# Per-head stacking inside on-chip memory, biases loaded as rows, and a separate piece order for each group

## The diff under test

Groups 1 to 3 are restacked straight from `prep` to `kst` and `qst`, by six transfers of 64 KB for each head; each head has a semaphore, and the first score product of a head waits for its own six. The scratch tensor is gone. The transfers of a group are issued by head, and the loads of x and context for groups 2 and 3 and the small loads stand behind all of group 1's. The three bias vectors are loaded as 28 rows of 128 elements, transposed by TensorE in a new piece (`biasT`, slot 44) and halved and copied by VectorE there. The slots of the other pieces are given for each group on its own.

```diff
@@ -54,14 +55,20 @@
 SHIFT = 5
 PRESUM = 1
 
-TAIL = (2, 0, 2, 5, 8, 10, 4, 7, 13, 14, 16, 18, 20, 21)
-LAST_TAIL = (1, 0, 5, 0, 2, 2, 5, 6, 7, 7, 9, 10, 10, 12)
-VALS = 2
-STAT1, PREP1 = 2, 3
-STACKS = (0, 2, 7, 8)
-SMALL, ZERO, DERIVE = 32, 68, 73
-SPLITS = (49, 54, 55, 57, 61, 65)
-UP_FILL = (78, 79, 80, 85)
+TAILS = ((1, 0, 3, 5, 9, 12, 3, 7, 10, 14, 16, 17, 19, 20),
+         (2, 0, 2, 4, 9, 11, 4, 7, 13, 14, 18, 20, 23, 23),
+         (0, 3, 2, 5, 6, 9, 2, 9, 12, 14, 21, 22, 22, 22),
+         (5, 1, 5, 2, 2, 7, 5, 6, 7, 12, 13, 14, 15, 22))
+VALS_AT = (1, 18, 38, 54)
+STAT_AT = (19, 25)
+PREP_AT = (1, 22, 32)
+STACKS = (28, 4, 5, 6)
+SMALL = 30
+BIAS = 44
+ZERO = 72
+DERIVE = 81
+SPLITS = (50, 54, 55, 60, 61, 65)
+UP_FILL = (78, 86, 85, 79)
 
 
 def plan():
@@ -85,19 +92,18 @@
             slots[NC * h + LAG + c + PRESUM].append(("presum", h, c))
     for g in range(G):
         last = per_group * (g + 1) - NC + LAG + NC
-        steps = zip(TAIL if g < G - 1 else LAST_TAIL, tail(g))
+        steps = zip(TAILS[g], tail(g))
         for at, piece in steps:
             slots[last + at].append(piece)
-        slots[per_group * g + VALS].append(("vals", g))
+        slots[VALS_AT[g]].append(("vals", g))
+        if g > 1:
+            slots[STAT_AT[g - 2]].insert(0, ("stat1", g))
         if g > 0:
-            at = per_group * (g - 1)
-            if g > 1:
-                slots[at + STAT1].insert(0, ("stat1", g))
-            slots[at + PREP1].insert(0, ("prep", g))
+            slots[PREP_AT[g - 1]].insert(0, ("prep", g))
     slots[0][:0] = [("stat1", 0), ("prep", 0), ("stack", 0), ("init",), ("stat1", 1)]
     for j in range(1, HG):
         slots[STACKS[j]].insert(0, ("stack", j))
-    for at, kind in ((SMALL, "small"), (ZERO, "zero"), (DERIVE, "derive")):
+    for at, kind in ((SMALL, "small"), (BIAS, "biasT"), (ZERO, "zero"), (DERIVE, "derive")):
         slots[at].append((kind,))
     for u, n in enumerate(SPLITS):
         slots[n].append(("split", u))
@@ -127,7 +133,7 @@
     return seq
 
 
-MISC = ("shift", "vals", "denT", "denB", "norm2", "route1", "route2", "route3")
+MISC = ("biasT", "shift", "vals", "denT", "denB", "norm2", "route1", "route2", "route3")
...
-            for g in range(1, G):
-
-                for w in (KH, KL, QH, QL):
-                    if w == KH:
-                        sp.wait_ge(k_rdy, g)
-                    elif w == QH:
-                        sp.wait_ge(q_rdy, g)
-                    sp.dma_start(scratch[g, w], prep[g % 2][:, w, :].bitcast(F32)).then_inc(scr[g], 16)
-                sp.wait_ge(scr[g], 64)
+            def restack(g, j):
+
+                h, src = HG * g + j, prep[g % 2]
+                rows = slice(HR * j, HR * j + HR)
+                if j == 0:
+                    sp.wait_ge(k_rdy, g)
                 if g >= 2:
-
-                    sp.wait_ge(t_full, (g - 1) * HG * NC)
-                for q, (k_src, q_src) in enumerate(blocks):
-                    to = slice(HR * q, HR * q + HR)
-                    sp.dma_start(kst[g % 2][to].bitcast(F32),
-                                 scratch[g, k_src].rearrange("(j r) d -> r j d", j=HG)).then_inc(stk[g], 16)
-                    sp.dma_start(qst[g % 2][to].bitcast(F32),
-                                 scratch[g, q_src].rearrange("(j r) d -> r j d", j=HG)).then_inc(stk[g], 16)
-                if g == 1:
-                    for later in range(2, G):
-                        load_rows(later)
-                    for j, src in enumerate((g_xattn, g_ffn)):
-                        sp.dma_start(gates[:, j:j + 1], src.rearrange("(a b) -> a b", a=1).to_broadcast((P, 1)))\
-                            .then_inc(ld_small, 16)
-                    for dst, src in ((bias_g, bgate), (bias_u, bup)):
-                        sp.dma_start(dst[:], src.rearrange("n (c p) -> p (n c)", p=P),
-                                     allow_slow_non_contiguous=True).then_inc(ld_small, 16)
-                    sp.dma_start(bias_s[:], bs_up.rearrange("(c p) -> p c", p=P),
-                                 allow_slow_non_contiguous=True).then_inc(ld_small, 16)
-                    sp.dma_start(bd_raw[0:NR, :], bdown).then_inc(ld_small, 16)
-                    for r in (NR, NR + 1):
-                        sp.dma_start(bd_raw[r:r + 1, :], bs_down.rearrange("(a n) -> a n", a=1)).then_inc(ld_small, 16)
-                    sp.dma_start(brt[:], bg.rearrange("(e a) -> e a", a=1)).then_inc(ld_small, 16)
-                    sp.dma_start(wrt_raw[:], Wg.rearrange("(k p) e -> p k e", p=P)).then_inc(ld_small, 16)
-                elif g == 2:
-                    sp.dma_start(sup_raw[:], Ws_up.rearrange("(k p) h -> p k h", p=P)).then_inc(ld_sup, 16)
-                    load_expert(0)
+                    sp.wait_ge(t_full, (h - 2 * HG + 1) * NC)
+                for q, (k_src, _) in enumerate(blocks):
+                    sp.dma_start(kst[g % 2][HR * q:HR * q + HR, j, :].bitcast(F32), src[rows, k_src, :].bitcast(F32))\
+                        .then_inc(stk[h], 16)
+                if j == 0:
+                    sp.wait_ge(q_rdy, g)
+                for q, (_, q_src) in enumerate(blocks):
+                    sp.dma_start(qst[g % 2][HR * q:HR * q + HR, j, :].bitcast(F32), src[rows, q_src, :].bitcast(F32))\
+                        .then_inc(stk[h], 16)
+
+            for j in range(HG):
+                restack(1, j)
+            for later in range(2, G):
+                load_rows(later)
+            for j, src in enumerate((g_xattn, g_ffn)):
+                sp.dma_start(gates[:, j:j + 1], src.rearrange("(a b) -> a b", a=1).to_broadcast((P, 1)))\
+                    .then_inc(ld_small, 16)
+            sp.dma_start(bias_rows[0:NRC, :], bgate.rearrange("n (c p) -> (n c) p", p=P)).then_inc(ld_small, 16)
+            sp.dma_start(bias_rows[NRC:2 * NRC, :], bup.rearrange("n (c p) -> (n c) p", p=P)).then_inc(ld_small, 16)
+            sp.dma_start(bias_rows[2 * NRC:NBIAS, :], bs_up.rearrange("(c p) -> c p", p=P)).then_inc(ld_small, 16)
+            sp.dma_start(bd_raw[0:NR, :], bdown).then_inc(ld_small, 16)
+            for r in (NR, NR + 1):
+                sp.dma_start(bd_raw[r:r + 1, :], bs_down.rearrange("(a n) -> a n", a=1)).then_inc(ld_small, 16)
+            sp.dma_start(brt[:], bg.rearrange("(e a) -> e a", a=1)).then_inc(ld_small, 16)
+            sp.dma_start(wrt_raw[:], Wg.rearrange("(k p) e -> p k e", p=P)).then_inc(ld_small, 16)
+            for j in range(HG):
+                restack(2, j)
+            sp.dma_start(sup_raw[:], Ws_up.rearrange("(k p) h -> p k h", p=P)).then_inc(ld_sup, 16)
+            load_expert(0)
+            for j in range(HG):
+                restack(3, j)
 
...
                     elif g == 3:
-                        act.wait_ge(scr[1], 64)
+                        for j in range(HG):
+                            act.wait_ge(stk[HG + j], 96)
...
                     elif W_RING[u] >= PREP[1]:
-                        act.wait_ge(scr[G - 1], 64)
+                        for j in range(HG):
+                            act.wait_ge(stk[HG * (G - 1) + j], 96)
...
                         .then_inc(derived, 1)
+                elif kind == "biasT":
+                    n, b, _u = misc[piece]
+                    dve.wait_ge(m_full, n + 1)
+                    v.tensor_scalar(bias_half[:], ps_m[b][:, 0:NBIAS], 0.5, None, ALU.mult)
+                    v.tensor_copy(bias[:], ps_m[b][:, 0:NBIAS]).then_inc(m_free[b], 1)
...
                     if g == 0 and c == 0:
                         pe.wait_ge(stk0[j], N_ENGINE[j])
                         pe.wait_ge(stk_dma[j], 16 * N_DMA[j])
-                    elif j == 0 and c == 0:
-                        pe.wait_ge(stk[g], 96)
+                    elif c == 0:
+                        pe.wait_ge(stk[h], 96)
                     wait(pe, nm_rdy, h * NC + c - 1)
...
+                elif kind == "biasT":
+                    to = m_bank(piece)
+                    pe.wait_ge(ld_small, N_SMALL * 16)
+                    nc.tensor.transpose(to[:, 0:NBIAS], bias_rows[:], ident[0:NBIAS, 0:NBIAS]).then_inc(m_full, 1)
```

More of the change, by code:

```diff
@@ L41 @@
 EPS = 1e-5
+NBIAS = 2 * NRC + NSC
 STACK = 3 * HR
@@ L156, in build @@
     o_rows = out.rearrange("b s d -> (b s) d")
-    scratch = nc.dram_tensor("scratch", [G, 4, P, D], F32, kind="Internal").ap()
     order = Order()
@@ L216, in build @@
         mv2, ve2, rs2 = sb("mv2", [P, 2]), sb("ve2", [P, 1]), sb("rs2", [P, 1])
-        bias_g, bias_u, bias_s = sb("bias_g", [P, NRC]), sb("bias_u", [P, NRC]), sb("bias_s", [P, NSC])
-        bg_h, bs_h = sb("bg_h", [P, NRC]), sb("bs_h", [P, NSC])
+        bias_rows = sb("bias_rows", [NBIAS, P])
+        bias, bias_half = sb("bias", [P, NBIAS]), sb("bias_half", [P, NBIAS])
+        bias_g, bias_u = bias[:, 0:NRC], bias[:, NRC:2 * NRC]
+        bg_h, bs_h = bias_half[:, 0:NRC], bias_half[:, 2 * NRC:NBIAS]
         brt = sb("brt", [NE, 1])
@@ L252, in build @@
```

(7 more changed lines are left out.)

## The program it belongs to

```
qh, kh, vh = heads of layernorm(x), ctx, ctx        # each head 32 x 512
qk = einsum('bdm,bdn->bmn', qh, kh) / sqrt(32)
x  = x + tanh(g_xattn) * einsum('bmn,bcn->bcm', softmax(qk), vh)
y  = layernorm(x)
gate = y @ Wg + bg                                   # 8 experts, 6 of them routed, 2 shared
w    = softmax of the top 6 of gate
h    = silu(y @ Wgate + bgate) * (y @ Wup + bup)     # per routed expert, width 256
out  = sum over experts of w * (h @ Wdown + bdown) + silu(y @ Ws_up + bs_up) @ Ws_down + bs_down
x    = x + tanh(g_ffn) * out
```

## Baseline

| | value |
|---|---|
| time, median of 3 runs (lowest to highest) | 244.35 us (241.65 to 244.68) |
| profiled execution: time; span of its slowest core (core 6) | 245.03 us; 243.2 us |
| TensorE (PE) busy, whole span | 213.9 us, 88% |
| VectorE (DVE), ScalarE (ACT), GpSimd (POOL) busy | 117.3, 109.8, 136.3 us |
| TensorE busy from 8 to 21, 21 to 40, 40 to 60, 60 to 80, 80 to 100 us | 11.56, 11.98, 17.78, 17.78, 18.88 us |
| TensorE busy from 120 to 180 and 180 to 240 us | 58.39, 59.96 us |
| score product's wait for the reads from scratch | 9.1 us in 3 waits |
| issue to landing, median: `arena<-scratch` 256 KB, `scratch<-arena` 256 KB, `arena<-arena` 64 KB | 5.5, 2.4, 2.0 us |

### Profiler output for the unedited kernel

The page is one execution under the profiler, slowest core; times in us unless marked ns, Lnnn a source line. Parts: engine busy times, 40 slices in busy tenths (PEclk is TensorE's granted clock), DMA queues, the critical chain, the costliest instruction groups (busy, mean ns, idle before and its releaser), DMA issues. The chain is left out here.

```text
span 243.2 us, 3278 instructions; the slowest of 8 cores (236.0 to 243.2 us)
## 1 busy us (share of the span) xinstructions
PE 213.9 (88%) x1166; PEld 150.2 (62%) x1166; DVE 117.3 (48%) x206; ACT 109.8 (45%) x192; POOL 136.3 (56%) x124
## 2 busy tenths in 40 slices
PE   0588189988969999779999899999999999999994
PEld 0345153444435544338696688888888888888883
DVE  3887094768733883254349427413431342134314
ACT  5778076657635878611446233432333333243100
POOL 4227075849646699900264956676556756665320
PEclk9999769999995999999999999999999999999999
DMA  6459645998470000718999000000000000000004
GB/s 153 117 187 224 203 38 193 203 323 294 111 152 0 3 0 0 228 37 259 280 332 320 22 0 0 3 0 0 0 0 3 0 0 0 3 0 0 0 0 172
DMA packets 20063, 23.47 MB, mean 96 GB/s; under 512 B 5632, under 2 KB 11776, under 8 KB 20048
## 3 DMA queue, kind: packets, MB, share of 16 engines
q1 hardware_dynamic: 20048, 23.27, 33.8%
HBM read 18.40 MB, written 4.19 MB: 93 GB/s over the span
## 5 line engine op out<-in xcount | busy, mean ns | idle before, releaser
L649 DVE TENSOR_REDUCE negmax<-ps_s 128x1 fp32r<-128x512 f32 x64 | 42.4, 686 | 25.6 <-PE ps_s L806 25.1
L806 PE MATMUL ps_s<-arena 96*128 96x512 f32 x64 | 34.6, 547 | 19.6 <-DMA arena<-scratch 9.1
L467 POOL TENSOR_TENSOR arena<-probs,arena 128x512 fp32r<-128x512 f32 x30 | 38.8, 1293 | 17.2 <-ACT arena L569 17.2
L540 ACT ACTIVATE probs<-ps_t 128x512 f32<-128x512 f32 x64 | 36.5, 595 | 24.3 <-PE ps_t L827 23.8
L569 ACT ACTIVATE arena<-probs 128x512 fp32r<-128x512 f32 x30 | 19.0, 632 | 55.6 <-PE ps_s L766 21.8
L806 PEld LDWEIGHTS ps_s<-arena 96*128 96x128 f32 x64 | 14.6, 230 | 37.8 <-DVE negmax L649 12.0
L449 POOL TENSOR_TENSOR sdn_raw<-probs 128x512 f32<-128x512 f32 x16 | 20.6, 1287 | 26.1 <-ACT probs L540 21.6
L472 POOL TENSOR_TENSOR arena<-hv,arena 128x512 fp32r<-128x512 f32 x16 | 21.2, 1324 | 24.4 <-DVE arena L751 24.4
L827 PE MATMUL ps_t<-arena 97*128 97x512 f32 x64 | 29.3, 464 | 2.2 <-ACT arena L532 1.2
L764 PE MATMUL ps_t<-xt,arena 128*128 128x512 f32 (+1 forms) x64 | 23.6, 368 | 0.5 <-ACT hv L588 0.5
L764 PE MATMUL ps_s<-xt,arena 128*128 128x512 f32 (+1 forms) x64 | 23.4, 365 | 0.1
(11 more groups left out here) (151 smaller groups left out, 387.8 us busy)
## 6 DMA issues: line engine op xcount, KB each, us to landing
arena<-scratch SPq DMA_DIRECT2D x18, 256.0 KB, 5.5
scratch<-arena SPq DMA_DIRECT2D x12, 256.0 KB, 2.4
probs<-in_L_ffn_Wgate SPq DMA_DIRECT2D x5, 512.0 KB, 10.1
probs<-in_L_ffn_Wup SPq DMA_DIRECT2D x5, 512.0 KB, 11.0
probs<-in_L_ffn_Wdown SPq DMA_DIRECT2D x5, 512.0 KB, 10.3
xa<-in_x SPq DMA_DIRECT2D x4, 256.0 KB, 6.8
ct<-in_ctx SPq DMA_DIRECT2D x4, 256.0 KB, 7.3
sup_raw<-in_L_ffn_Ws_up SPq DMA_DIRECT2D x1, 1024.0 KB, 10.2
```

The lines of the kernel that those rows point to most:

```text
L467: gp.tensor_tensor(shaped(w_slot(u)[:, 1, :], src), src, shaped(w_slot(u)[:, 0, :], src).bitcast(F32), ALU.subtract).then_inc(wlo_rdy, 1)
L540: nc.scalar.activation(probs[:, g % 2, h % HG, c, :], ps_t[c % 2][:], ACT.Exp).then_inc(t_free, 1)
L649: v.tensor_reduce(negmax[:, h % 2, c:c + 1], ps_s[c % 2][:], axis=AX.X, op=ALU.max, negate=True)\
L806: mm(ps_s[c % 2][:], qst[g % 2][0:STACK, j, c * P:(c + 1) * P], kst[g % 2][0:STACK, j, :], start=True, stop=True).then_inc(s_full, 1)
```

## Measured

Change in run time: -0.87%.

| | before | after |
|---|---|---|
| time, median of 20 runs (lowest to highest) | 243.27 us (241.65 to 245.27) | 241.58 us (239.68 to 244.34) |
| ratio, with its 95% interval, without five runs of the kernel after that lie over 1.5% above its fastest | | 0.9913 (0.989 to 0.9936) |
| ratio of the medians above, of all runs | | 0.993 |
| profiled execution, span of the slowest core | 243.2 us (core 6) | 240.4 us (core 2) |
| DMA packets, MB moved | 20063, 23.47 | 15623, 20.32 |

A forecast was written before the change was run, and what follows sets the result against it. Attention was taken as held by TensorE's waits for memory moves, at most some 14 us in play. 244.35 - 2.5 - 1.1 - 5.2 = 235.5, or 236.5 us with some slow clock coming back; range 231 to 243.

The forecast's parts named there:

- the last term of the sum: Group 3's first score product in attention: its 2.22 us wait and 3.0 us of slow clock should go, 5.2 us together.
- Group 1's wait for its stacked heads: Group 1's first score product in attention: the 5.75 us wait is mostly moved, not removed, a gain of about 2.5 us.
- The pace of SyncE: SyncE's restack issues: 0.63 us a piece, 15.1 us per group; group 2's rows issued about 27 us, landing near 31.
- The wait of group 2's first score: Second wait in attention: should go, 1.1 us, also because the slow bias load becomes a load of rows.
- The reordered pieces behind each group's last head: Reordered tails of the groups in attention: counted as nothing.
- The feed-forward part stays: Feed-forward part after attention: stays as it is, full on TensorE.
- The way to lose: Attention: group 2's late rows hold VectorE and ScalarE until 36 us or more, clock stays cut; about 246 us, slower 0.07.

## Review

### Why the prediction was right in part, and wrong in its size

The forecast was 236.5 us, 8 us less than before; the kernel got 0.9% faster, 243.27 to 241.58 us. Its direction held, its size did not: the last term of the sum was the wrong one, the third wait with its slow clock, taken as 5.2 us.

The words of this part: the restack copies a group's queries and keys from `prep` into their stacked places; group 3 holds heads 12 to 15. Slot n is the n-th score product, counted from 0, so that slot 48 is head 12's first. Times by slot are means of the cores in one profiled execution.

**The main cause.** After the change attention was ahead of the kernel before by 5.0 us at slot 40 (57.0 against 62.0 us, means of the cores), and by only 1.9 us at slot 56 (79.5 against 81.4). The 3.1 us between are lost on group 3's restack. SyncE issues its 24 pieces one head after another behind the 1.5 MB of expert 0's weights and the 1 MB of the shared expert's. Before the change it got to these weights at 43.2 us, after it only at 50.9 us, held by group 2's 24 pieces, so that they travel right ahead of group 3's. The last of the weights lands at 65.8 us and head 12's last piece at 67.0 us, and the row maximum of its first score starts at 67.6; TensorE waited for these pieces on every core, 2.0 us in the mean, and on five cores the clock fell to 1.2 GHz for 3.4 or 6.8 us at 65 to 78 us, where before the change one core had such a stretch. Head 15's lands at 72.2 us, and ScalarE, which works in order, holds its first weight split, and every exponential behind it, for that (4.05 us on the slowest core, 1.0 us in the mean of all). With expert 0's load moved behind that restack and nothing else, head 12 landed at 60.1 us, slot 56 came at 75.7 us instead of 79.5, no core had a stretch at 1.2 GHz there, and the kernel took 242.4 us on a chip where the kernel before took 248.45 (0.976, against 0.991 for the change as it is in the runs of the result; the mean span of cores 4 to 7 was 233.1 us against 239.4, 0.974). The Trainium skill, in "DMA: Bandwidth & Descriptors", section "Queues, rings and completion order", says that each DMA engine consumes its descriptors in ring order; the landings agree, with head 12's last piece 1.2 us behind the last of the weights, and 12.0 us after the first issue for head 12 on core 2 (55.9 to 67.9), against 5.1 us for the third head of group 2 on the same core (44.2 to 49.3). Of the 6.9 us that the late expert load won for head 12, 2.5 us are an earlier issue by SyncE and the rest a faster landing.

Point by point:

- **Group 1's wait for its stacked heads mostly moves to the rows of x and context for group 2, which are issued later; gain 2.5 us.** Right, in place and size. Slot 16 comes 2.5 us earlier than before and slot 19 too (26.6 and 31.4 against 29.1 and 33.9 us). The pace of SyncE was right as well: the rows of x were issued at 28.06 us and landed for VectorE at 31.59 us, where 27 and 31 were worked out from 0.63 us a piece. Behind this stands a loss that the forecast did not have: the stacking pieces of group 0 moved to the slots where their heads begin, and slot 12 comes about 2 us later (23.4 against 21.3 us). It cost nothing by itself, since with these pieces back at their slots the wait for x ended at the same time (slot 19 at 31.3 us).
- **The wait of group 2's first score goes, 1.1 us.** Right in sign. Slot 32 gained 3.6 us in all, 1.1 us more than slot 19. The bias loads as rows, put alone into the kernel before, gave 0.33% (ratio 0.9967, 0.9946 to 0.9988), some 0.8 us.
- **The wait of group 3's first score goes with its slow clock, 5.2 us.** Here the forecast failed. It read 2.22 us of wait and 3.0 us of slow clock off core 6, the slowest. The other seven cores waited there 0 to 0.7 us in the kernel before, 0.5 us in the mean of all eight, and no other core had its clock cut there. There was little to win, since the time is that of the slowest core and core 7, without this wait's price, took 241.8 us where core 6 took 243.2; and in its place stood a wait that the change made longer. Between slots 40 and 56 the kernel lost 3.1 us where 5.2 us were to be won. Group 3's pieces were taken to be in time with no working of their own. Heads were counted for group 1 alone, by SyncE's issues; that count leaves out the weights that stand ahead of group 3's pieces, and the reader that needs all four heads and not the first: the first weight split, which writes over the part of `prep` that they are copied from.
- **The reordered pieces behind each group's last head count as nothing.** Nearly right for the last of them: from slot 56 to the first feed-forward result the kernel takes 34.7 us where it took 35.4. The order as a whole is worth more: with the restack and the row biases but the old slots, the first feed-forward result came at 115.7 us, 1.5 us later than with the new ones, and no earlier than with the row biases alone (115.5 us); on cores 4 to 7 it took 239.2 us against 239.4 for the kernel before. So the restack by itself brought about nothing.
- **The feed-forward part stays.** Right: 123.0 us from its first result to the end in both.
- **The way to lose: late rows that hold VectorE until 36 us, and a clock cut behind.** Its mechanism is there, at 31.6 us. With the old slots it ate the restack's whole gain: slot 16 came 4.4 us early and slot 19 0.4 us late.

One more thing was missed: waits in a chain like this do not add up. Loading group 2's rows ahead of half of group 1's restack won 2.8 us by slot 32 and 0.3 us by the first feed-forward result, because everything then met at group 3's pieces (5.3 us of TensorE's time on one core, with the clock at 1.2 GHz behind it). Together with the late expert load the same edit was worth 2.1 us more than that load alone at the first feed-forward result (1.1 us by the spans of cores 4 to 7, each against the kernel before on its own chip), and the two made 234.76 us of 242.87 (0.9667, 0.9635 to 0.97).

### What to carry to other kernels

Here, splitting a transfer that everybody waits for into many small ones shifted the cost to the engine that issues them. Write down its program with a time for each issue, put the loads between them in the order in which they are needed, and follow each buffer to the last reader that needs all of it as well as to the first that needs a part. And read a wait on all the cores before taking it as gain, and take away the last wait of a chain first: time won ahead of it only becomes part of it.

### What the runs showed of the hardware

- SyncE needs longer to issue a small transfer whose source is SBUF than a larger one out of device memory: 0.63 us for a 64 KB piece of 32 rows, and 0.47 us from start to start for 256 KB out of scratch. The two differ in size, rows and source at once, and which of these sets the price was not separated. A group's 24 pieces held it for 15.1 us where the ten transfers through scratch held it for 3.2 and 2.7 us. The Trainium skill, in "Perfetto Trace Analysis", section "DMA Instruction — HWDGE (DVE, Sync)", says that the profiled time of such an issue leaves out the movement of the data; the trace agrees, with 0.59 us in the row of a piece, its landing 2.0 us behind the start of the issue in the median, and 7.7 us for the last piece of head 12, behind the weights (60.20 to 67.91 us on core 2).
- The three bias loads element by element held SyncE from 25.21 to 33.20 us, one of them for 5.04 us with 6 KB to move; as rows they took it 1.6 us (25.17 to 26.78, with the row biases alone).
- The granted clock mostly followed the waits, but not by their length alone. In the kernel after, seven of the eight cores have a stretch of 3.4 or 6.8 us at 1.2 GHz that begins at 32 to 34 us, behind their wait for the rows of x (1.1 to 2.8 us of VectorE's time); the eighth waited there for 0.3 us and kept 2.4 GHz until 65.0 us, inside its wait of 4.2 us for head 12. With both loads moved, six of eight cores kept 2.4 GHz through all of attention, one of them across a wait of 2.2 us of TensorE; of the other two, one fell to 1.2 GHz for 3.4 us at 32.4 us with no wait of TensorE over 0.7 us between 16 and 32 us. With the row biases alone, one core kept 2.4 GHz across waits of 2.6 and 1.5 us.
